# Audio tower on one core: a wait ahead of VectorE's later taps, and three moves in the order of the engines' work

**Profile.** The page is one execution under the profiler, slowest core; times in us unless marked ns, Lnnn a source line. Parts: engine busy times, 40 slices in busy tenths (PEclk is TensorE's granted clock), DMA queues, the critical chain, the costliest instruction groups (busy, mean ns, idle before and its releaser), DMA issues.

```text
span 707.6 us, 15547 instructions
## 1 busy us (share of the span) xinstructions
PE 621.6 (88%) x4631; PEld 511.8 (72%) x4632; DVE 357.2 (50%) x1259; ACT 281.4 (40%) x683; POOL 266.6 (38%) x340
## 2 busy tenths in 40 slices
PE   2897899897889889888988978999999999999991
PEld 1694657566576566575755877999999999999981
DVE  3434575876746758667455341344434443444340
ACT  2244436163441442633424112554455445544440
POOL 2002323653633437534262422333333333333331
PEclk9959999999976999999999969999999999999996
DMA  3411053111120011001010764232333333323324
GB/s 95 134 48 35 28 240 85 43 24 33 43 50 18 27 49 44 16 9 37 17 46 17 203 169 104 48 46 47 52 52 45 48 51 52 45 48 51 53 30 141
DMA packets 44990, 42.86 MB, mean 61 GB/s; under 512 B 15693, under 2 KB 41765, under 8 KB 44780
## 3 DMA queue, kind: packets, MB, share of 16 engines
q1 hardware_dynamic: 29436, 25.29, 13.0%
q0 software_dynamic: 14160, 16.53, 12.5%
q10 hardware_dynamic: 1360, 0.60, 0.4%
HBM read 27.24 MB, written 17.42 MB: 63 GB/s over the span
## 4 chain that ended last, share of the span: by engine, by line
PE 67%; POOL 8%; issue 7%; DVE 7%; ACT 5%; DMA 2%; SPq 2%; POOLq 0%; ACTq 0%; DVEq 0%
PE ps L1716 15%; PE ps L1699 10%; PE ps L1704 7%; PE ps L1433 6%; PE ps L1474 6%; POOL rstd L616 4%; PE ps L1537 4%; PE ps L1500 4%; PE ps L1401 2%; PE ps L1732 2%; POOL routed L642 2%; PE ps L1571 1%; PE ps L1405 1%; ACT o_ln L830 1%; PE ps L1533 1%
## 5 line engine op out<-in xcount | busy, mean ns | idle before, releaser
L1716 PE MATMUL ps<-w,wide 128*128 x648 | 116.7, 330 | 3.9 <-issue 1.9
L947 ACT ACTIVATE area<-store 128x1158 f32 x54 | 63.2, 1170 | 123.1 <-DVE wide L1334 122.2
L1716 PEld LDWEIGHTS ps<-w,wide 128*128 128x128 f32 x648 | 103.9, 190 | 9.7 <-issue 9.6
L684 POOL DMA_INDIRECT total<-wide,dest x54 | 84.2, 1560 | 24.8 <-issue 13.0
L1699 PE MATMUL ps<-wide,area 128*128 128x128 f32 x648 | 82.4, 278 | 0.0
L613 POOL TENSOR_TENSOR minus<-fill,mv 125x3 f32<-125x3 f32 x32 | 11.5, 361 | 184.5 <-DVE mv L1010 184.3
L1699 PEld LDWEIGHTS ps<-wide,area 128*128 128x128 f32 x648 | 80.5, 194 | 0.1
L368 POOL TENSOR_TENSOR idle<-idle 1x1 f32<-1x1 f32 x62 | 11.3, 183 | 168.5 <-DVE wide L1351 138.9
L1351 DVE SCALAR_TENSOR_TENSOR wide<-ps,gate_of,x_area 128x192 f32<-128x192 f32 x54 | 22.6, 418 | 103.1 <-PE ps L1716 103.1
L1334 DVE TENSOR_SCALAR wide<-ps,area 128x128 f32<-128x128 f32 x162 | 46.9, 345 | 39.4 <-issue 35.4
L642 POOL DMA_INDIRECT routed<-x,slots x48 | 59.1, 1232 | 17.4 <-issue 17.4
(11 more groups left out here) (184 smaller groups left out, 1065.5 us busy)
## 6 DMA issues: line engine op xcount, KB each, us to landing
x_area<-routed SPq DMA_DIRECT2D x54, 129.5 KB, 2.1
w<-in_w POOLq DMA_DIRECT2D x1, 4608.0 KB, 14.4
store<-in_w SPq DMA_DIRECT2D x8, 384.0 KB
x_area<-in_x SPq DMA_DIRECT2D x7, 375.0 KB
total<-resid SPq DMA_DIRECT2D x8, 281.2 KB
out_rows<-total SPq DMA_DIRECT2D x1, 2250.0 KB, 9.0
store<-in_w SPq DMA_DIRECT2D x16, 96.0 KB
x_area<-in_x SPq DMA_DIRECT2D x14, 72.0 KB
```

Of the source, the lines that this page charges most:

```text
L684: nc.gpsimd.indirect_dma_start(total, bass.IndirectOffsetOnAxis(ap=dest[p][:, 0:1], axis=0), yo[p][:, :], None, compute_op=ALU.add).then_i ...
L947: nc.scalar.activation(w1[p], store[:, ds(e, 1), :].rearrange("p o w -> p (o w)"), ACT.Copy).then_inc(w1_sb.sem, 1)
L1716: last = mm(ps[6 + p][:, 0:D], hid[p][:, m, :], w2[:, ds(e, 1), m, :].rearrange("p o d -> p (o d)"), start=(m == 0), stop=(m == FC - 1))
```

**Timings so far.**

- median of 3 runs: 704.89 us (703.11 to 708.97)
- profiled execution, its own time: 709.42 us
- its span: 707.6 us
- mean granted TensorE clock: 0.934
- PE busy: 621.6 us (88%)
- DVE busy: 357.2 us (50%)
- ACT busy: 281.4 us (40%)
- POOL busy: 266.6 us (38%)

**Reference program.**

```python
h = conv_general_dilated(h, w_dw, (1,), 'SAME', feature_group_count=d) + b_dw   # 7 taps, per channel
h = relu(einsum('od,bds->bos', w_pw[:, :, 0], h) + b_pw)                        # pointwise
h = reduce_window(h, max, 2 by 2)                                               # 750 -> 375 positions
y = real(fft2(transpose(h)))
h = (y - mu) * rsqrt(var + EPS) * gamma + beta                                  # layernorm 0
q, k, v = silu(xn @ Wq), silu(xn @ Wk), silu(xn @ Wv)                           # xn = layernorm(h), 1
energy = (q @ k.T) * decay
out = (energy @ v) * sigmoid(xn @ Wg1 @ Wg2)
h = h + layernorm(out @ Wo) * ln_w + ln_b                                       # layernorm 2
logits = layernorm(h) @ Wg + bg                                                 # layernorm 3, called x2
# top 2 of 8 experts for each token, then relu(x2 @ W1 + b1) @ W2 + b2, weighted and added to h
```

**Modification.** There are four edits. VectorE gets a wait for GpSimd's second inverse deviation of batch c (the one that x2 is normalised with), between the pooling of the second half and the taps from the third on. ScalarE copies the two halves of the transposed xn of batch b out of PSUM ahead of the first relu of the pointwise product of batch a_, where it did so behind it. TensorE runs nine further idle products (128x128 with the identity) once, in the step of the first pointwise batch, after the wait for the tables of the Fourier transform. And TensorE's four rank products of batch c come behind the k transposes of batch b, where they came ahead of them.

```diff
@@ -893,9 +893,9 @@
                 do(x_, keep_xT, 0, 1, p)
                 do(x_, first_tap, 0, p)
                 do(x_, keep_xT, 1, 0, p)
-                do(a_, relu, 0)
                 do(b, keep_xnT, 0)
                 do(b, keep_xnT, 1)
+                do(a_, relu, 0)
                 do(a_, relu, 1)
                 do(c, norm_o)
                 do(b, keep_q, 0)
@@ -1055,6 +1055,9 @@
                 dve.wait_ge(resid_sb.sem, resid_sb.count(c))
                 layernorm_stats(c, 3, lambda i: resid[:, ds(c * NC_ + i, 1), :].rearrange("p o d -> p (o d)"),
                                 cvar_sb, 1)
+
+            def until_rstd_r(c):
+                dve.wait_ge(crstd_sb.sem, crstd_sb.count(c, 1))
 
             def repeat_x2(c):
                 dve.wait_ge(x2_sb.sem, x2_sb.count(c))
@@ -1238,6 +1241,7 @@
                 do(c, add_resid)
                 do(c, stats_r)
                 do(a_, pool_pairs, 1)
+                do(c, until_rstd_r)
                 do(x_, tap, 0, 3, p)
                 do(x_, tap, 1, 1, p)
                 do(x_, tap, 0, 4, p)
@@ -1642,6 +1646,7 @@
                 do(b, keys, 0)
                 if first(a_):
                     pe.wait_ge(in_a.sem, in_a.count(0))
+                    keep_clock(9)
                 do(a_, dft_channels, 0)
                 do(a_, dft_channels, 1)
                 do(b, values, 1)
@@ -1660,8 +1665,8 @@
                 do(b, score, 0)
                 if c is not None and b is None:
                     keep_clock(5)
+                do(b, transpose_k)
                 do(c, rank)
-                do(b, transpose_k)
                 do(b, score, 1)
                 do(b, attend, 0)
                 do(b, chunk_state, 0)
```

**After the run.** The kernel now needs 3.6% less time.

The changed kernel takes 681.55 us, the median of 4 runs (678.08 to 682.98), against 706.93 us before (703.11 to 709.04, 4 runs). The ratio is 0.964, with a 95% interval of 0.958 to 0.970: 25.4 us less. The profiled execution after took 678.08 us with a span of 676.2 us, so the two traces differ by 31.4 us, some 6 us more than the medians.

What follows compares the result with a forecast made beforehand. Until about 408 us TensorE was taken to set the time, with gaps where it waits for a short chain on other engines. The terms 9 + 6 - 2 + 2 + 2 gave 17 us, so 688 us, range 677 to 699.

Steps and rivals of the forecast that it cites:

- the largest gap: Ahead of TensorE's x2 transposes: GpSimd's power kept short beside held-back taps saves 9 us over five batches.
- the clock's term: Low-clock stretch at 205 us: may go too with smaller gaps, worth a few us, counted as 2 us.
- The early xnT copies: ScalarE's copies before the first relu: queries follow the pointwise product, 1.1 us a batch in seven batches, 6 us counted.
- the rank swap: Rank behind the k transposes: ends later, holds back VectorE's placement, loses 0.3 us in six batches, 2 us.
- The idle products in the ramp: Nine products in a 1.7 us ramp gap: up to 5 us gained or 1 us lost, 2 us counted.
- What was feared: Held taps delay pointwise a microsecond or two per batch, a new gap lowers the clock: 713 us; slower given 0.02.

**Why the prediction was right, and where its sum was not.**

**What carried the gain.** VectorE's wait for GpSimd's inverse deviation is the main cause: put alone into the kernel before, it took the time from 708.77 to 687.15 us, 21.6 of the 25.4 us that the whole change gave. The chain is this. GpSimd's operations on three elements a partition are blocked while VectorE runs taps (the multiply-adds of the depthwise convolution, two inputs in SBUF) back to back. In the kernel before the power that gives this deviation was 4.97 us long, from 294.14 to 299.11 us, beside taps, and 0.85 us where no tap ran; in the changed kernel it is 0.85 us. ScalarE's normalisation of x2, the router's input, waits for it, and TensorE's transposes of x2 for that, 2.2 us in a steady batch. The forecast read this chain rightly and named it the largest gap.

The Trainium skill, page "SBUF — State Buffer", section "Who interferes with whom", says that a VectorE instruction with two SBUF inputs contends with a GpSimd instruction that reads SBUF, and that the port pair which they share is an exclusive lock. The traces agree: with the wait taken out of the changed kernel a subtraction lasted 4.18 us, where its median is 0.21 us, and ended at 209.21 us, 0.05 us after the last of five taps. The same section says that the order of issue decides which of the two blocks. The recorded starts don't show that here: the subtraction is recorded from 205.03 us, 0.28 us ahead of the first tap, and yet was the one blocked.

**The step that missed: the size of the clock's term.** The forecast counted 9 us for TensorE's waiting ahead of the x2 transposes, and 2 us for a stretch at the lower clock that might go with smaller gaps: 11 us in all. Measured, the wait alone gave 21.6 us. The 9 us were right: the waiting fell from 13.9 us in seven batches to 4.3 us in two, 9.6 us less. The term that was too small is the clock's, as 12 us are left beside the waiting. A gap of this size can bring the granted clock of what follows to its lower level. In the profiled execution before, one steady batch had its Fourier products over positions at 3.73 us for 18 instead of 1.94, and took 50.9 us where its neighbours took 44.3 and 44.6; that one stretch is worth some 6 us by itself. How the 12 us divide over such stretches in the unprofiled executions stays open: between the profiled ones 7.3 us lie in the ramp, ahead of where the wait acts. One of seven executions of the unchanged kernel took 693.08 us at a mean granted clock of 0.960, while the median one took 708.45 us at 0.939: 15 us between two executions of the same program.

Two runs show that the gap can do this. With the wait alone taken out of the changed kernel the gap grew to 3.3 us, the Fourier products of all five batches with taps beside them fell to 0.50 of the clock, and the kernel took 729.5 us, 21 us more than the kernel before the change. With GpSimd just as blocked but nine idle products in that gap, none of the Fourier products fell, and it took 699.0 us. So of the 48 us that the wait is worth inside the changed kernel, 30 go through the clock and 17.5 through x2's delay. (One of four executions without the wait took 718.06 us; from it the clock's share is 19 us.) The Trainium skill, page "TensorE: Matmul & The Clock Gate", section "What's actually happening", says that the throttled state is the default and that activity releases it. The trace agrees with the fall: Fourier and router products took 10.03 us at 0.50 right behind the 3.3 us gap, and 5.29 us at 1.00 in the batch without that gap. It shows no release by them, as TensorE is recorded busy throughout these 10.03 us and stayed at 0.50.

**The early xnT copies.** The forecast counted 6 us for ScalarE's copies of xn, transposed, ahead of the relu: seven gaps of 1.1 us. The gaps did vanish (7.7 us in the kernel before, none after), but with the copies put back behind the first relu the kernel took 683.71 us, 2.2 us more. Why so little comes of 7.7 us isn't shown. TensorE may meet later waits that don't move with it, or the clock takes the gain: at nearly the same mean granted clock (0.952 and 0.954) the kernel without the early copies took 682.81 to 684.39 us and the changed one 678.08, some 5 us apart. Without VectorE's wait the copies probably hurt: x2 was as late, and the gap ahead of it was up to 3.3 us with them and up to 2.3 in the kernel before. But the kernel with the longer gap also had the idle products and the rank swap; the copies weren't tried alone.

**The rank swap.** The forecast counted 2 us lost by moving the rank products behind the k transposes. Undone, the kernel took 680.99 us, no difference beside a spread of 678.08 to 682.98. The swap exchanges two waits of the same size: 5.4 us ahead of the second scores for 5.4 us ahead of the k transposes. Reading that the k transposes would have to wait for their bank was right; its price was not.

**The idle products in the ramp.** The forecast counted 2 us of up to 5 for nine idle products ahead of the first Fourier transform. The profiled executions of before and after differ by 5.3 us at the end of the ramp. All five kernels profiled with these products had the higher clock there, and one of three without them. But with the products taken out of the changed kernel the median was 681.95 us, 0.4 us more, so the term has no support from the medians.

**What was feared.** VectorE's later taps did not hold up the pointwise products: TensorE's waits ahead of them are 2.4 us in total in both kernels, and VectorE still had 0.65 us left ahead of the router's result in a steady batch, of the 3.4 us before. The five terms (9 for the waiting, 6 for the copies, 2 lost by the swap, 2 for the ramp, 2 for the clock) add up to 17 us against 25.4 measured. By the medians the clock's term was some 10 us too small, and the copies' some 4 us too large; that 681.55 us fell inside the range of 677 to 699 us is in part luck, since errors of opposite sign met in the sum.

**What to carry to other kernels.**

Before a small GpSimd operation on the way to TensorE, look at what VectorE runs beside it: a 0.85 us operation that lasts 5 us beside VectorE's work may be blocked by it, as here, and making VectorE wait 1.5 us for it can cost nothing if VectorE idles later. Price a TensorE gap twice: once for the waiting, and once for the products behind it if the clock falls, which here cost more than the waiting; and when TensorE is sped up ahead of a wait that doesn't move, expect the gap to grow by what was won. To tell the two prices apart, fill the gap with idle products and leave the delay as it is.

**What the runs showed of the hardware.**

The loss from the clock isn't gradual in the profiled executions. With gaps of up to 2.3 us ahead of the x2 transposes one of five batches had both groups of Fourier products fully at the lower level (another had part of its first group there, 2.86 us), with gaps of 3.1 to 3.3 us all five had. Nor does it take a gap of 2 us: in the changed kernel the clock was at 0.50 from 279.2 us on, behind 1.9 us in which TensorE was busy for 1.15. No run isolates those stretches or says what they cost. GpSimd being blocked also works the other way: VectorE's first tap behind the wait lasted 1.79 us instead of 0.99, since it met GpSimd's product for q (267.06 to 268.22 us) and ended 0.79 us behind it.
